# Row turning after the x-projection, du turned before the scan loop, and a first expert layer on halves and quarters

**Profiler page.** One profiled execution on the slowest core, in us unless ns is written; L12 is line 12 of the kernel. 1 busy time (PEld: TensorE's weight loads), 2 busy tenths in 40 slices (PEclk: granted clock), 3 DMA queues, 4 the chain that ended last, 5 costly groups with the idle time before them and its releaser, 6 DMA issues.

```text
span 66.0 us, 2039 instructions; the slowest of 8 cores (64.3 to 66.2 us)
## 1 busy us (share of the span) xinstructions
PE 57.5 (87%) x848; PEld 41.9 (63%) x848; DVE 36.2 (55%) x82; ACT 32.5 (49%) x96; POOL 22.9 (35%) x36
## 2 busy tenths in 40 slices
PE   4999986969999999596979799999894999999930
PEld 1327724949886567375748486778440799999910
DVE  1000044303934985999899997798385345634230
ACT  1500045406795859965999999000035505494000
POOL 4000000270023025289989988798000016000000
PEclk9999999999999999999999999999999985699999
DMA  0798999999732102949994000000000000000001
GB/s 0 153 267 165 255 250 230 231 297 293 268 136 109 64 0 72 258 120 282 277 377 174 0 15 0 0 0 10 0 0 0 0 0 10 0 10 0 0 0 35
DMA packets 2388, 7.19 MB, mean 109 GB/s; under 512 B 463, under 2 KB 1248, under 8 KB 2124
## 3 DMA queue, kind: packets, MB, share of 16 engines
q1 hardware_dynamic: 2330, 7.03, 38.1%
q10 hardware_dynamic: 50, 0.04, 0.6%
HBM read 6.85 MB, written 0.07 MB: 105 GB/s over the span
## 4 chain that ended last, share of the span: by engine, by line
PE 47%; DMA 26%; SPq 9%; DVE 7%; ACT 3%; issue 3%; DVEq 0%
DMA wmin_s<-in_w_min 16%; PE P L366 7%; PE W L354 7%; DMA dt_both<-dt 6%; PE W L483 6%; PE W L464 5%; DMA c_rows<-proj 4%; PE P L464 4%; SPq L198 3%; PE W L270 3%; PE P L270 2%; DVE hb L729 2%; PE P L420 2%; SPq L178 2%; ACT a L599 2%
## 5 line engine op out<-in xcount | busy, mean ns | idle before, releaser
L729 DVE TENSOR_TENSOR_SCAN hb<-a,W 128x608 f32<-128x608 f32 x10 | 13.8, 1410 | 1.4 <-PE W L354 1.0
L885 POOL TENSOR_TENSOR hb<-hb,c_all 128x608 f32<-128x608 f32 x10 | 13.5, 1368 | 2.8 <-DMA c_all<-c_rows 1.6
L354 PE MATMUL W<-diagB,duT 38*64 38x152 f32 x192 | 9.1, 300 | 2.1 <-DVE hb L729 1.7
L599 ACT ACTIVATE a<-dt_both,Aneg 128x148 f32<-128x148 f32 x32 | 10.1, 408 | 0.7 <-DMA dt_both<-dt 0.7
L354 PEld LDWEIGHTS W<-diagB,duT 38*64 38x64 f32 x192 | 6.0, 132 | 4.8 <-issue 3.5
L522 ACT ACTIVATE rstd<-mv,eps 76x1 f32<-76x1 f32 x3 | 0.9, 295 | 15.0 <-DVE mv L641 15.0
L217 PE MATMUL P<-zeros 128*128 128x512 bf16 x18 | 6.7, 521 | 0.9 <-POOL zeros L853 0.9
L366 PE MATMUL P<-hb,fold 128*64 128x152 f32 x80 | 6.3, 298 | 0.0
L865 POOL TENSOR_SCALAR diagD<-cst,s 128x128 f32<-128x128 f32 x3 | 1.8, 605 | 11.5 <-DMA s<-in_small 11.5
L366 PEld LDWEIGHTS P<-hb,fold 128*64 128x64 f32 x80 | 4.9, 136 | 1.0 <-issue 0.8
L640 DVE BATCH_NORM_STATS2 st<-P 76x6 f32<-76x192 f32 x2 | 0.7, 362 | 8.0 <-PE P L227 7.4
(11 more groups left out here) (133 smaller groups left out, 94.1 us busy)
## 6 DMA issues: line engine op xcount, KB each, us to landing
w_s<-in_w SPq DMA_DIRECT2D x2, 1728.0 KB, 13.1
c_all<-c_rows SPq DMA_DIRECT2D x4, 152.0 KB, 3.8
wmin_s<-in_w_min SPq DMA_DIRECT2D x1, 576.0 KB, 10.5
fuse_s<-in_w_fuse SPq DMA_DIRECT2D x1, 432.0 KB, 9.2
xw_s<-in_xw SPq DMA_DIRECT2D x1, 402.0 KB, 4.2
win_s<-in_w_in SPq DMA_DIRECT2D x1, 291.8 KB, 7.7
xw_s<-in_xw SPq DMA_DIRECT2D x1, 268.0 KB, 5.7
wide_s<-in_wide SPq DMA_DIRECT2D x1, 171.0 KB
```

The source lines that it names most:

```text
L354: last = mm(halves[64 * h:64 * h + 64, i, d], lhsT=duT[64 * i:64 * i + LEN, c, d, 64 * hh:64 * hh + 64], rhs=diagB[64 * i:64 * i + LEN, jh ...
L599: last = A(a[:, n % AB, :, j, 1:], src, ACT.Exp, scale=Aneg[:, col:col + 1])
L729: V.tensor_tensor_scan(flat(hb[:, n % HB]), flat(a[:, n % AB]), in_piece(n), 0.0, ALU.mult, ALU.add)\
L885: G.tensor_tensor(hb[:, n % HB], hb[:, n % HB], c_all[:, jh].rearrange("p j q l -> p q j l"), ALU.mult)\
```

**Old kernel.**

| what | value |
|---|---|
| time, median of 2 runs | 69.15 us (68.15 and 70.15) |
| the profiled execution: its own time, its span | 68.15 us, 66.2 us (core 7) |
| spans of the 8 cores | 64.3 to 66.2 us |
| mean granted TensorE clock of cores 0, 1, 2, 6; of 3, 4, 5, 7 | 1.000; 0.974 to 0.977 |
| busy: PE, DVE, ACT, POOL | 87%, 55%, 49%, 35% of the span |
| first and last scan's start on core 7 | 27.05, 42.11 us (the last two pieces in halves) |
| first expert layer on core 7, from the chain of waits | 52.72 to 58.77 us |

**Task.**

```python
h = tokens(x)                                  # 16 images, 38 rows of 192
xp = layernorm(h) @ bm_in_w.T + bm_in_b        # two directions, the second flipped
# one scan block of 384 channels and 16 states for each direction
u = silu(conv(xc)); dtx, Bm, Cm = split(u @ xproj_w.T)
dt = softplus(dtx @ dt_w.T + dt_b)
h_t = exp(dt * A) * h_{t-1} + dt * Bm * u;  y_t = sum_n(h_t * Cm)
y = (y + u * D) * silu(z)
h = h + layernorm((out_f + out_b) @ bm_out_w.T + bm_out_b) * ln_g + ln_b
# gated experts on t = layernorm(h)
scores = softmax(mean_over_rows(t) @ Wg.T)     # only the largest is kept
h1 = gelu(t @ W1[e] + b1[e])                   # 192 -> 768, 3 experts
out = h + sum_e(w[e] * (h1 @ W2[e] + b2[e]))
```

**Modification.**

- The turned rows of B are made from the copied x-projection by four matmuls against the identity, after the first step-size product. Products of u with the last fused weight are moved behind the step-size products. Fillers are distributed anew.
- The step sizes of chunk 0 are turned in two parts, to two banks. du of chunks 1 and 2 is made and turned ahead of the loop; the gating of chunk 0 sums its directions on VectorE.
- The loads of w1 and b2 are issued in the scan loop, around that of w2.
- t2 is only centred; the factor rstd3 goes into the matrix it is turned with, which has two further columns for the mean of each image.
- The first layer takes rows 0 to 127 in matmuls of 128 by 64 and rows 128 to 191 in matmuls of 64 by 64: 72 matmuls. One logit matmul replaces two. The second layer begins with expert 0, ahead of the bias part. The first-layer gate weights move from w_in to the small constants, and the constants grow from 168 to 244 columns.

```diff
+FILL = {"loads": 10, "ln1": 6, "xT": 1, "proj": 3, "dt": 3,  "ln2": 13, "t2T": 1}
...
-        STEP_BANK = P[1]
+        STEP = [P[1][:, 0:STOK], P[7][:, 2 * STOK:3 * STOK]]
+        T2_TURNED = P[3][:, 0:2 * TURN].rearrange("p (k t) -> p k t", k=2)
...
-            sp.dma_start(b2_s[:], b2).then_inc(ld["b2"], 16)
-            sp.dma_start(w1_s[:], w1).then_inc(ld["w1"], 16)
...
+            sp.dma_start(w1_s[:], w1).then_inc(ld["w1"], 16)
             sp.dma_start(w2_s[:], w2).then_inc(ld["w2"], 16)
+            sp.dma_start(b2_s[:], b2).then_inc(ld["b2"], 16)
...
+            def turn_b():
                 for d in range(2):
                     for i in range(GROUP):
                         first = i * TOK + d * LEN
-                        last = mm(BT_BANK[d][64 * i:64 * i + 64, 0:STATE], lhsT=u[:, c, first:first + 64],
-                                  rhs=wxp_s[:, c, 0:STATE], start=(c == 0), stop=(c == CHUNKS - 1))
-                return last
+                        last = mm(BT_BANK[d][64 * i:64 * i + 64, 0:STATE], lhsT=proj[0:STATE, first:first + 64],
+                                  rhs=ident[0:STATE, 0:STATE], start=True, stop=True)
+                last.then_inc(s["BT_full"], 1)
...
-                if c == 0:
-                    fuse_out(2)
-                if c == 1:
-                    pe.wait_ge(s["sz_made"], 1)
-                    back_b(0)
-                    back_b(1)
-                    keep_clock("u2", 7)
             last.then_inc(s["xp_full"], 1)
-            back_b(2).then_inc(s["BT_full"], 1)
+            pe.wait_ge(s["sz_made"], 1)
             keep_clock("proj", 7)
...
             for c in range(CHUNKS):
-                mm(DT[c], lhsT=wdt_s[BCR:, c * 128:(c + 1) * 128], rhs=proj[BCR:],
+                mm(DT[c], lhsT=wdt_s[BCR:, c * 128:(c + 1) * 128], rhs=proj[BCR:, 0:STOK],
                    start=True, stop=True).then_inc(s["dt_full"], 1)
-            def steps():
-                pe.wait_ge(s["dt_made"], 1)
-                pe.wait_ge(s["diag_made"], 2)
-                for hh in range(2):
-                    for h in range(2):
-                        last = mm(STEP_BANK[64 * h:64 * h + 64, hh * STOK:(hh + 1) * STOK], lhsT=ident[:, 64 * hh:64 * hh + 64],
-                                  rhs=dt[:, 0], start=True, stop=True)
+                if c == 0:
+                    turn_b()
+            def step(hh):
+                if hh == 0:
+                    pe.wait_ge(s["diag_made"], 2)
+                for h in range(2):
+                    last = mm(STEP[hh][64 * h:64 * h + 64], lhsT=ident[:, 64 * hh:64 * hh + 64], rhs=dt[:, 0], start=True, stop=True)
                 last.then_inc(s["steps_full"], 1)
...
+            fuse_out(2)
             keep_clock("dt", 2)
-            pe.wait_ge(s["wf_made"], 2)
-            steps()
+            pe.wait_ge(s["sp_sum_made"], 1)
+            pe.wait_ge(s["diagD_made"], CHUNKS)
+            open_y(0)
+            pe.wait_ge(s["dt_made"], 1)
+            step(0)
             du_back(0, 1)
             pe.wait_ge(s["sp_sum_made"], 2)
-            pe.wait_ge(s["diagD_made"], CHUNKS)
-            open_y(0)
+            step(1)
             scan_in(0)
+            pe.wait_ge(s["wf_made"], 2)
             scan_in(1)
-            open_y(1)
+            du_back(1, CHUNKS)
...
-                    du_back(1, CHUNKS)
+                if n == 5:
+                    pe.wait_ge(s["a_made"], 4)
+                    open_y(1)
                 if n == 7:
...
-                    mix_out(0)
+                    mix_sum(0)
...
             pe.wait_ge(s["t2_made"], 1)
-            for k in range(DIM // 64):
-                for r in range(2):
-                    last = mm(P[3][64 * r:64 * r + 64, k * TOK:(k + 1) * TOK], lhsT=t2[:, 64 * k:64 * k + 64], rhs=identT,
-                              start=True, stop=True)
+            pe.wait_ge(s["turn3_made"], 1)
+            for part, r in ((0, 0), (1, 1), (2, 0), (2, 1)):
+                last = mm(T2_TURNED[64 * r:64 * r + 64, part // 2], lhsT=t2[:, 64 * part:64 * part + 64], rhs=turn3[:], start=True, stop=True)
             last.then_inc(s["tT_full"], 1)
-            for m in range(2):
-                last = mm(P[1][0:HALF, m * GROUP:(m + 1) * GROUP], lhsT=t2[:, m * HALF:(m + 1) * HALF], rhs=of_image,
-                          start=True, stop=True)
-            last.then_inc(s["sum_full"], 1)
-            keep_clock("t2T", 5)
+            keep_clock("t2T", 4)
             pe.wait_ge(s["t2T_made"], 1)
             pe.wait_ge(ld["w1"], 16)
-            for e in range(EXPERTS):
+            def logits_of():
+                pe.wait_ge(s["sum_made"], 1)
+                pe.wait_ge(s["lanes_made"], 1)
+                mm(LOGITS, lhsT=ones[:].broadcast_to([128, 128]), rhs=t2wg[:, 2].rearrange("p b e -> p (b e)"), start=True, stop=True)\
+                    .then_inc(s["logits_full"], 1)
+            def up_128(e, first):
+                for f in range(FPE):
+                    for h in range(2):
+                        last = mm(up_out(e, f)[64 * h:64 * h + 64], lhsT=w1_s[:, e * FPE + f, 64 * h:64 * h + 64], rhs=t2T[:, 0],
+                                  start=(first and f < 2), stop=(not first and f >= FPE - 2))
+                    if (e, f) == (0, FPE // 2 - 1):
+                        logits_of()
+                return last
+            def up_64(e, first):
                 for f in range(0, FPE, 2):
-                    i = (e * FPE + f) // 2
-                    for k in range(DIM // 64):
-                        for h in range(2):
-                            for r in range(2):
-                                last = mm(up_out(e, f + r)[64 * h:64 * h + 64], lhsT=w1_s[64 * r:64 * r + 64, i, k, 64 * h:64 * h + 64],
-                                          rhs=t2T[64 * r:64 * r + 64, k], start=(k == 0), stop=(k == DIM // 64 - 1))
-                    if (e, f) == (0, 0):
-                        pe.wait_ge(s["sum_made"], 1)
-                        pe.wait_ge(s["lanes_made"], 1)
-                        for k in range(2):
-                            gate = mm(LOGITS, lhsT=ones[:].broadcast_to([HALF, 128]),
-                                      rhs=t2wg[:, k].rearrange("p b e -> p (b e)"), start=(k == 0), stop=(k == 1))
-                        gate.then_inc(s["logits_full"], 1)
-                last.then_inc(s["up_full"], 1)
+                    for h in range(2):
+                        for r in range(2):
+                            last = mm(up_out(e, f + r)[64 * h:64 * h + 64],
+                                      lhsT=w1_s[64 * r:64 * r + 64, FT + (e * FPE + f) // 2, 64 * h:64 * h + 64],
+                                      rhs=t2T[64 * r:64 * r + 64, 1], start=(first and f == 0), stop=(not first and f == FPE - 2))
+                return last
+            up_128(0, True)
+            up_64(0, False).then_inc(s["up_full"], 1)
+            up_64(1, True)
+            up_128(1, False).then_inc(s["up_full"], 1)
+            up_128(2, True)
+            up_64(2, False).then_inc(s["up_full"], 1)
             pe.wait_ge(ld["w2"], 16)
...
             mixed = [p for f in range(0, FPE, 2) for p in ((f, 0), (f, 1), (f, 2), (f + 1, 1), (f + 1, 0), (f + 1, 2))]
+            down(0, mixed, False)
             pe.wait_ge(ld["b2"], 16)
             pe.wait_ge(s["gcol_made"], 1)
-            pe.wait_ge(s["hid_made"], 1)
             for block in range(3):
                 part(b2_s[:], gcol[:].rearrange("p b l -> p (b l)"), block, block % 2, False)
-            down(0, mixed, False)
...
             act.preload_act_table_set(LOG_EXP)
             A(Aneg[:], s128[:, C_ALOG:C_D], ACT.Exp).then_inc(s["a_log_exp"], 1)
...
             soft_log(1, 2, 2)
+            act.wait_ge(s["wf_full"], 2)
+            A(wf[:, 2], P[4][:, 0:DIM], ACT.Copy).then_inc(s["wf_made"], 1)
             act.wait_ge(s["a_neg"], 1)
             act.wait_ge(s["a_zeroed"], AB)
-            for n in range(4):
+            for n in range(3):
                 decays(n)
             keep_duT(1, CHUNKS)
-            for n in range(4, NP):
+            for n in range(3, NP):
                 decays(n)
...
             step_size_later()
-            scan(0)
             step_in(1, 2)
-            for n in range(1, NP - 2):
+            for n in range(NP - 2):
                 scan(n)
                 if n == 6:
-                    gate_y(0, 2)
+                    gate_sum(0, 2)
...
             moments(3, h2[:], st3, mv3)
+            V.tensor_scalar(t2[:], h2[:], mv3[:, 0:1], None, ALU.subtract).then_inc(s["t2_made"], 1)
             dve.wait_ge(s["rstd_made"], 3)
-            V.tensor_scalar(t2[:], h2[:], mv3[:, 0:1], rstd3[:], ALU.subtract, ALU.mult).then_inc(s["t2_made"], 1)
+            V.tensor_scalar(turn3[:], turn, rstd3[:], None, ALU.mult).then_inc(s["turn3_made"], 1)
             dve.wait_ge(s["tT_full"], 1)
```

(127 more changed lines are left out.)

**After the run.** Run time went up by 1.6%.

| | before | changed |
|---|---|---|
| time, median of all executions | 68.64 us (13 runs, 67.46 to 72.53) | 70.09 us (14 runs, 68.50 to 71.82) |
| ratio, 95% interval | | 1.016 (1.009 to 1.023) |
| the profiled execution: its own time, its span | 68.15 us, 66.2 us | 68.97 us, 67.2 us (core 6) |
| cores with a mean granted clock of 0.99 or more | 130 of 200 (25 executions) | 38 of 112 (14 executions) |
| median span of those cores | 64.6 us | 64.6 us |

The ratio leaves disturbed executions out; the medians hold them. The kernel is 1.6% slower. The last two rows divide the question: a core whose TensorE keeps its clock has the same median span in both kernels, and fewer cores keep it. The time is that of the slowest of eight cores.

A forecast was written before the change was run, and what follows sets the result against it. Two chains were taken to bound it, up to the first scan and after the scan loop: 0.8 us less at the loop and 1.2 at the end, 2.0 in all, against 68.15 profiled and 69.15 median; 66.4 us, range 64.4 to 68.2.

The forecast's parts named there:

- The end: After the scan loop, norm through second expert layer: 1.2 us less, from 0.5 norms and turning, 0.3 logit, 0.4 first layer.
- Norms and turning up to the first layer's start: After the loop: centring without the root, four turning matmuls for six, two sums, a smaller copy; about 0.5 us less.
- the first layer with its logit matmul: First expert layer: 72 matmuls instead of 108 save 0.4 us, one logit matmul instead of two 0.3.
- du ahead of the loop: Between scan 0 and scan 1: du, 0.45 us, moves mostly into VectorE's wait for the first scan input; 0.4 us less.
- The earlier x-projection: Ahead of the first scan: projection ends about 1.2 us earlier, but work before the step size leaves 0.4 us gain.
- the split step turning: Ahead of the scans: turning the step sizes in two parts gives about 0.1 us less.
- the wider constants: At the start: the wider constants load ahead of the weights and cost 0.1 us.
- The clock: In the loop: less filler before lets TensorE's clock fall, 3 us at half clock make about 71 us; slower 0.06.

**Why the prediction was wrong.**

The prediction was 66.4 us, 2.0 us less; measured was 1.6% more, and the median of 70.09 us lies outside the range up to 68.2.

The main cause has two halves. First, the change's own gain is cancelled: to sum chunk 0's two directions it puts an addition of two SBUF tiles on VectorE in the loop, which is held until GpSimd's running product ends. It takes 1.38 us where 0.24 is its length. The next scan starts 1.35 us later, GpSimd stands idle until that scan is done, and its last product, which the last sum over the states needs, ends 1.3 us later. With that part alone in the old kernel the time was 1.026 of it (1.018 to 1.034); with it alone undone in the changed kernel the time was 0.992 of the old (0.980 to 1.005), against 1.016. On cores at full clock the old and the changed kernel have the same median span, 64.6 us. Second, TensorE's clock falls to its lower level before or early in the loop far more often: 38 of 112 cores keep a mean of 0.99 or more, against 130 of 200 before. The other 74 have 66.6 us in the median, and in all 14 executions the slowest of the eight is one of them.

Point by point:

- **The end, 1.2 us less: right.** From the loop's last ys (the last addition of the two directions) to the last result it is 14.9 us instead of 16.1. Norms and turning up to the first layer's start give 0.4 us (5.08 instead of 5.49), where 0.5 was forecast, and the first layer with its logit matmul 0.8 (4.65 instead of 5.42), where it was 0.7.
- **du ahead of the loop, 0.4 us: right on a core whose clock stays.** From scan 0's start to scan 6's end it is 9.67 us (core 7) instead of 10.05 (core 0 of before). With du made and turned in the loop again, and the old gating, it was 10.05 on all cores without a fall there. Where the clock falls it is 11.24 us in the changed kernel (core 0), 1.6 us more.
- **The earlier x-projection, 0.4 us: nothing.** From the first convolution to the first scan both kernels need 10.42 us (core 0 of each: 15.31 to 25.73, 15.06 to 25.48). The x-projection's copy starts 1.15 us earlier, but two fillers, a step-size product and the turning matmuls then stand ahead of the diagonals, which start 1.55 us after that copy instead of 0.24. The prediction named them and set too little for them. Two smaller terms, 0.1 us less for the split step turning and 0.1 more for the wider constants, have no run of their own.
- **The summed gating of chunk 0, 1.3 us more: not in the sum.** This is the step that failed: the prediction put the new way of summing chunk 0's directions at nothing, without a reason. I took it for an exchange of two short operations for two others and never asked where their inputs lie: the old ones read PSUM, the new addition only SBUF, beside an engine that multiplies SBUF tiles without pause. The Trainium skill has this, on the page SBUF — State Buffer, section "Who interferes with whom": a VectorE instruction with two SBUF inputs contends with a GpSimd instruction that reads SBUF; the shared ports are an exclusive lock, and the order of issue decides who waits. The trace agrees: the product started first, and the addition took 1.38 us and ended with it, or 0.85 us on the core where the product was nearer its end.
- **The clock: seen, but priced at 6%.** The prediction named a fall of TensorE's clock in the loop, after less filler ahead of the scans, as the way to the slower side. It is what sets the slowest core. With eight more fillers in TensorE's gaps 24 of 32 cores kept the clock instead of 38 of 112. The clean pair has chunk 0 gated as before and w1 loaded ahead of the loop: 38 of 40 cores and 66.32 us with the fillers, 19 of 40 and 67.89 us without. That the prediction's 71 us for this case comes near the measured 70.09 is in part luck: one fall in the loop costs 1.6 us, not the 3 or more that 71 us needs, and the held addition, which it did not have, adds 1.3. TensorE did less before it fell: 2.36 us busy of 3.5 from 26 us on, against 2.77 before and 3.32 with fillers, all on core 0. The Trainium skill, page TensorE: Matmul & The Clock Gate, section "What's actually happening", says that the lower level is the default and activity releases it; the direction agrees.
- **w1 in the loop: not in the sum.** Its place alone did not move the falls at 30 to 35 us (with w1 ahead of the loop and nothing else changed 14 of 32 cores kept the clock). But with the old gating and the fillers, the kernel took 71.42 us with w1 in the loop and 66.32 with w1 ahead of it; TensorE's stops of 1.5 us and more and the 10 us at half clock were gone in the second. In the changed kernel itself cores with a mean under 0.935 are 5 of 112, in four of 14 executions, against 8 of 200 before, so this is no main part of its 1.6%.

With the old gating, the fillers and w1 ahead of the loop the time was 66.32 us, 0.978 of the kernel before (0.968 to 0.988), and cores at full clock had 63.05 us in the median instead of 64.6. That is the 1.2 us of the end and the 0.4 of du; the rest of the forecast 2.0 us was never there. The kernel before was not run with more fillers, so how much of the gain in time they would give by themselves is open.

Open stays why TensorE stops, waiting for nothing that the profile shows, while weights come in. Every such stop, 19 in all the profiles, stands at the same place of TensorE's instruction stream, whichever matmul is there, and 14 of 40 cores have one of 0.5 us or more with w1 in the loop against 1 of 40 with w1 ahead of it. That its instructions arrive late behind the weights fits both, but no trace shows their arrival. Cores with means under 0.935 come in another way too: with w1 ahead of the loop and no fillers there were 4 of 40, and in the old kernel 4 of the 8 in 200, and each of these fours is one die in one execution.

**What to carry to other kernels.**

Before an addition is moved to VectorE beside a busy GpSimd, look where both its inputs lie: here the operations with one input in PSUM took their own time, and the one with both in SBUF took what was left of the neighbour's instruction. Follow such a delay over the other engine as well: VectorE won most of it back, GpSimd did not. When waits of TensorE are closed or work is taken from it, compare its busy time stretch by stretch in the part that follows, and refill the gaps in the same change; the price of a fall is paid by the slowest core, so count cores, not their mean. A large load that is moved costs nothing in the chain and may still stop an engine: look for stops that nothing releases.

**What the runs showed of the hardware.**

- One held instruction of 76 columns, 1.38 us instead of 0.24, cost the whole kernel 1.2 to 1.3 us (64.6 us against 63.4 without it, 65.8 against 64.6 with it added to the old kernel, each the median of cores at full clock).
- A fall of the clock ahead of the scans cost 1.2 us (core 7 of the changed kernel: first convolution to first scan 11.62 us against 10.42), one in the loop 1.6 us, one in the old first layer about 0.6 us (from gate to the last copy 6.58 us on core 7 against 5.95 on core 0). Where it falls decides its price.
- TensorE stood 2.59 us inside a run of equal matmuls and then ran 10 us at half clock, although it was busy without a pause for most of them (3.50 of 3.50 us from 42.5 us on, granted clock 0.50). Stops of 1.50 us on two other cores of that execution were followed by no fall.
- TensorE's 19 stops of 0.25 us or more, in seven kernels, stood ahead of its 339th matmul record (once the 338th), also where eight matmuls had been put in front.
